# Weight loads issued from other places, a shorter setup, and two buffers for split q and k, in a four-layer transformer kernel

## The chip, the cores and the metric

One core of one Trainium2 chip runs the whole program. The metric is the device time of one execution in microseconds. A core has five engines that run their own instruction streams and meet at semaphores: TensorE (PE, matmuls and transposes), VectorE (DVE), ScalarE (ACT), GpSimd (POOL) and SyncE (SP, which here only issues DMAs). ScalarE and GpSimd issue DMAs too; each issue is an instruction in the order of its engine.

## The reference

Activations `x` are 16 sequences (batches) of 128 tokens by 128 features. Eight blocks follow each other, each added to `x` after a layer norm of its input:

```
x = x + L0_xattn(_layernorm(x), ctx, ...)   # linear attention, 16 heads; q and k: relu, / softplus(scale), cubed, renormed
x = x + L0_ffn(_layernorm(x), ...)          # causal attention (16 heads of 8), then 8 experts, top 2 of them
x = x + L1_xattn(_layernorm(x), ctx, ...)   # cross attention, q from x, k and v from ctx
x = x + L1_ffn(_layernorm(x), ...)          # 8 experts, top 1
x = x + L2_xattn(_layernorm(x), ctx, ...)   # cross attention with an additive mask
x = x + L2_ffn(_layernorm(x), ...)          # 8 experts, top 1
x = x + L3_xattn(_layernorm(x), ctx, ...)   # 16 heads of 64, q and k normalised
x = x + L3_ffn(_layernorm(x), ...)          # dense, int8 weights
```

## The kernel before

**Stages.** The setup (`setup_dve`, `setup_act`); the linear attention (`lin_*`, some 20 to 82 us); three times an attention and a routed expert stage (`attn_*` and `routed_*` with `lay` = 0, 1, 2); then `attn3_*` and `out_*`. The attention of `lay` 0 is that of `L0_ffn`, those of 1 and 2 are `L1_xattn` and `L2_xattn`. Each engine has a function of its own for each stage, so the order of work on an engine is the order written there.

**The attention pipeline.** `pipeline` calls `body(s)` for steps c = -4 to 16. In step c TensorE works on several batches at once: it transposes the normalised x of batch c+3 (`transpose_x`, L179) and projects it (L187, or L190 and L191); transposes the split q and k of batch c+2 (`transpose_q`, L200, `transpose_k`, L208); computes the scores of batch c+1 by rows (L234), whose row maximum VectorE takes (L586, or L580); and for batch c the scores by columns (L255), the subtraction of the maximum (`transpose_max`, L243, and L264) and probabilities times v (`probs_v`, L276). For batch c-1 it transposes the heads and the output (L286, L294) and multiplies by the output weights (`out_project`, L301).

**Splitting.** To have precise scores from bf16 matmuls, q and k of a batch are split into three bf16 parts, laid side by side in `qs` and `ks` (128 x 1024 each). GpSimd does that: `split_k`, `keep_v` (which copies v into `vaug`) and `split_q` for batch c+3 (v: c+2). ScalarE then copies the transposes out of PSUM (`keep_qT` L393, `keep_kT` L397; in layer 0 VectorE does the second, L572). `qs` and `ks` are single buffers: `split_k(s)` waits until the transposes of batch s-1 are done (`kt_ready`), `split_q` likewise (`qt_ready`).

**Residual.** `out_project` writes a part of bank 7; VectorE adds the bias (`residual`, L618, semaphore `y_done`), and `transpose_max` of the next step, which writes the same bank, waits for `y_done`.

**Gathers.** A routed stage leaves its rows in HBM (`rows_in`). GpSimd fetches them by indirect DMA (L492 two for each batch ahead of layer 1; L508 one each ahead of layer 2 and 3), and VectorE adds them to x (L500, L516). The first four batches are fetched at the end of `routed_pool`, the others in steps of the next attention: for layer 1 one pair a step in steps -4 to 7, for layer 2 six in step -4 and two in each of the three steps after. In layer 2 the last eight batches are collected in one go at the end of step 1.

**Weights.** ScalarE issues them: `lin_w` first; after `lin_act` the three of layer 0's experts and the attention weights of layers 1 and 2; and `load_layer(n)` ahead of the attention of layer n (w1, w3, b1, b2; before layer 2 also three arrays of layer 3). SyncE fills `rows_in` with zeros after the ctx loads of the linear attention.

## Time and profile before

| | us |
|---|---|
| runs | 1175.23, 1179.03, 1181.37; median 1179.03 |
| profiled execution | 1175.09, span of its instructions 1173.3 |
| TensorE busy | 913.1 (78% of the span) |
| VectorE, GpSimd, ScalarE busy | 747.5, 662.8, 630.9 |
| mean granted TensorE clock | 0.897 of full speed |

Rows of a timeline give the start and the length of an instruction in us, its engine and line, the operation, what it writes and reads, and in brackets how long the engine had been idle before and what released it. A row with "q" behind the engine (ACTq) is the issue of a DMA. Starts of neighbouring instructions on one engine may lie closer than their lengths, since they overlap; what an instruction takes from a busy engine is the distance of the starts.

### The profile page before, as it was taken

The numbers are of one execution on the slowest core, as the hardware profiler recorded it, in microseconds if no ns is written. First come the engines' busy times: TensorE is split into PE (matmuls) and PEld (weight loads), VectorE is DVE, ScalarE is ACT, GpSimd is POOL, SyncE is SP. The second block draws the span as 40 slices with busy tenths as digits, with TensorE's granted clock in tenths as the row PEclk, the third lists the DMA queues.
The fourth block names the chain that finished last, engine by engine and source line by source line (L and its number), as shares of the span: only waits on it lengthen the run. The fifth ranks groups of instructions, "written<-read, shape, count | busy, mean of one in ns | idle before, by whom it ended". The sixth has DMA issues, their size and how long they took to land.

```text
span 1173.3 us, 30812 instructions
## 1 busy us (share of the span) xinstructions
PE 913.1 (78%) x9301; PEld 669.2 (57%) x9301; DVE 747.5 (64%) x2735; ACT 630.9 (54%) x1915; POOL 662.8 (56%) x904
## 2 busy tenths in 40 slices
PE   2645999860993888866948999759578999999868
PEld 1522556540992555646826666559245666666657
DVE  5854877862343777853447677734568777777754
ACT  2742666530552677742425666424266878787753
POOL 3754576547666888645485667355564555455510
PEclk9986999975996799977958999869789999999989
DMA  3073000001226000002270000012100000000001
GB/s 116 18 307 132 3 0 0 1 26 49 73 83 217 26 26 23 4 26 62 63 289 13 8 9 3 18 51 67 45 21 6 10 9 4 9 9 8 1 2 36
DMA packets 50354, 54.90 MB, mean 47 GB/s; under 512 B 7248, under 2 KB 43600, under 8 KB 49232
## 3 DMA queue, kind: packets, MB, share of 16 engines
q1 hardware_dynamic: 39840, 29.01, 7.8%
q10 hardware_dynamic: 6320, 16.30, 3.7%
q0 software_dynamic: 4096, 8.40, 2.2%
q8 instruction: 48, 0.79, 0.3%
q14 instruction: 50, 0.41, 0.1%
HBM read 34.02 MB, written 19.66 MB: 46 GB/s over the span
## 4 chain that ended last, share of the span: by engine, by line
PE 44%; DVE 15%; POOL 15%; issue 11%; ACT 9%; DMA 2%; SPq 1%; ACTq 1%; POOLq 0%; DVEq 0%
PE bank L1483 7%; PE bank L1039 6%; PE bank L1049 5%; ACT shared L1613 4%; PE bank L217 3%; PE bank L1502 3%; POOL rows_in L1368 3%; DVE shared L580 3%; PE bank L276 2%; POOL qs L699 2%; POOL ks L699 2%; PE bank L1511 2%; POOL grouped L508 2%; PE bank L286 1%; DVE ss L1706 1%
## 5 line engine op out<-in xcount | busy, mean ns | idle before, releaser
L407 ACT ACTIVATE shared<-bank 128x512 f32<-128x512 f32 x192 | 104.2, 595 | 47.0 <-PE bank L264 45.0
L1381 POOL TENSOR_TENSOR shared<-early,one 128x512 f32<-128x512 f32 x85 | 88.2, 1040 | 68.5 <-PE bank L1039 68.5
L1797 POOL TENSOR_TENSOR shared<-shared,rec 128x512 f32<-128x512 f32 x64 | 78.7, 1246 | 74.5 <-DVE rec L1691 74.5
L1613 ACT ACTIVATE shared<-bank,m 128x128 f32<-128x128 f32 x256 | 90.8, 381 | 50.8 <-DVE m L1686 50.7
L586 DVE TENSOR_REDUCE m<-bank 128x4 f32<-128x512 f32 x128 | 82.0, 682 | 35.8 <-PE bank L234 35.4
L699 POOL TENSOR_TENSOR ks<-qkv,one 128x384 bf16<-128x384 f32 x96 | 69.5, 724 | 50.4 <-PE bank L208 31.4
L1791 POOL TENSOR_TENSOR early<-early 128x1024 f32<-128x1024 f32 x32 | 60.8, 1901 | 63.2 <-ACT early L1590 63.1
L580 DVE CUSTOM_DVE_ANT_0 shared<-bank,amf 128x128 bf16<-128x128 f32 x256 | 56.7, 286 | 30.4 <-issue 30.4
L699 POOL TENSOR_TENSOR qs<-qkv,one 128x384 bf16<-128x384 f32 x96 | 69.1, 720 | 3.8
L276 PE MATMUL bank<-shared,vaug 128*32 128x128 f32 x1536 | 63.5, 283 | 0.3 <-ACT shared L407 0.3
L1325 DVE TENSOR_SCALAR shared<-bank,b1s 128x128 f32<-128x128 f32 x92 | 28.0, 346 | 50.7 <-PE bank L1039 50.7
L393 ACT COPY shared<-bank 128x1024 bf16<-128x1024 bf16 x48 | 48.5, 1010 | 20.3 <-PE bank L200 20.2
L1613 ACT ACTIVATION_READ_ACCUMULATOR shared<-bank,m 128x1 f32 x256 | 56.3, 220 | 0.0
L1686 DVE TENSOR_REDUCE m<-bank 128x4 f32<-128x512 f32 x64 | 41.2, 685 | 20.4 <-PE bank L1502 20.2
L234 PE MATMUL bank<-shared 64*128 64x128 bf16 x768 | 40.2, 227 | 16.7 <-ACT shared L397 6.6
L1511 PE MATMUL bank<-consts,shared 128*128 128x128 f32 x256 | 38.8, 282 | 18.2 <-POOL shared L1797 18.2
L1696 DVE COPY w<-bank 128x512 f32<-128x512 f32 x64 | 42.9, 688 | 13.9 <-PE bank L1511 12.7
L1039 PE MATMUL bank<-early,shared 128*128 128x128 f32 x368 | 51.7, 286 | 0.0
L234 PEld LDWEIGHTS bank<-shared 64*128 64x128 bf16 x768 | 23.5, 97 | 46.8 <-issue 28.3
L179 PE MATMUL bank<-consts,xn 128*128 128x128 f32 x48 | 17.1, 357 | 42.5 <-DVE xn L549 16.1
L1049 PE MATMUL bank<-w,shared 128*128 x368 | 48.9, 276 | 0.2
L1368 POOL DMA_INDIRECT rows_in<-early,slot x32 | 31.2, 974 | 31.2 <-DVE slot L1271 22.7
(349 smaller groups left out, 2805.0 us busy)
## 6 DMA issues: line engine op xcount, KB each, us to landing
rows_in<-w SPq DMA_DIRECT2D x4, 2048.0 KB, 14.5
rows_in<-shared SPq DMA_DIRECT2D x85, 64.0 KB, 1.6
ctx<-in_ctxT SPq DMA_DIRECT2D x64, 64.0 KB, 1.8
early<-in_w ACTq DMA_DIRECT2D x2, 2048.0 KB
w<-in_w ACTq DMA_DIRECT2D x2, 2048.0 KB
early<-in_w ACTq DMA_DIRECT2D x3, 1024.0 KB, 17.9
early<-rows_in SPq DMA_DIRECT2D x46, 64.0 KB, 1.8
extra<-rows_in SPq DMA_DIRECT2D x39, 64.0 KB, 1.7
```

Of the source, the lines that this page charges most:

```text
L276: mm = nc.tensor.matmul(K.pO[32 * a:32 * a + 32, u * T:(u + 1) * T], K.vaug[:, s.par, unit_head(u, a), :], K.pt[:, u % 2, a * T:(a + 1) * ...
L407: nc.scalar.activation(K.pt[:, u % 2, :], K.pC[u % 2][:, :], ACT.Exp).then_inc(K.exp_done, 1)
L580: op = nc.vector.tensor_tensor_reduce(K.masked[:, u, a, :], K.pS[u % 2][:, a * T:(a + 1) * T], K.amf[:, 0, :], 1.0, 3.0 * NEG, ALU.add, AL ...
L586: nc.vector.reduce_max(unit_max(K, u), K.pS[u % 2][:, :].rearrange("p (a k) -> p a k", a=G), AX.X).then_inc(K.smax_done, 1)
L699: return nc.gpsimd.tensor_tensor(out, x, one.to_broadcast(list(x.shape)), ALU.mult)
L1039: mm = nc.tensor.matmul(hidden_bank(K, j, hb), K.w1t[:, j % 2, hb * T:(hb + 1) * T], F.xtT[:, j % 2, :], start=True, stop=True)
L1049: mm = nc.tensor.matmul(K.pY[j % 2][:, 0:D], K.th[:, j % 2, hb, :], one_of(F.w3, e, hb), start=(hb == 0), stop=(hb == F.blocks - 1))
L1368: nc.gpsimd.indirect_dma_start(K.rows_in, bass.IndirectOffsetOnAxis(ap=slot[:, b:b + 1].bitcast(U32), axis=0), K.ffn[kind].rx[:, b, :], No ...
L1381: nc.gpsimd.tensor_tensor(K.w1t[:, j % 2, :], F.w1[:, bass.ds(e, 1), :].rearrange("p a n -> p (a n)"), K.one[:, :].to_broadcast([D, 4 * T] ...
L1483: op = nc.tensor.matmul(free(f"{'QKV'[which]}{half}")[:, :], src, K.w3qkv[:, which, half * 512:(half + 1) * 512], start=True, stop=True)
L1613: op = nc.scalar.activation(K.pt[:, u % 2, a * T:(a + 1) * T], K.pS[u % 2][:, a * T:(a + 1) * T], ACT.Exp, bias=K.m[:, h:h + 1], accum_out ...
L1797: nc.gpsimd.tensor_tensor(p, p, K.rec[:, 4 * u:4 * u + 4].unsqueeze(2).to_broadcast([T, 4, T]), ALU.mult).then_inc(K.p3_ready.sem, 1)
```

## The change

1. `setup_dve` is cut in three: the preparations for later layers (`setup_columns`) follow `lin_dve`, the chain on `scale0` that ends in `consts_ready` (`setup_scale`) stands inside `lin_dve` at step -2, behind the statistics of batches 0 and 1. TensorE waits for `consts_ready` ahead of the first `project`, not ahead of everything.
2. The three expert weights of layer 0 and the attention weights of layers 1 and 2 are issued by SyncE, between `amf` and the zero fill.
3. The weights of layers 1 and 2 are issued by ScalarE inside the attention of that layer: w1 at the end of step -1, w3 of step 0, the rest of step 1 (`load_experts`).
4. `qs` and `ks` get two buffers, by the parity of the batch. `split_k` and `split_q` wait for the transposes of batch s-2.
5. `transpose_q` and `transpose_k` stand ahead of `out_project`.
6. In layer 1 `keep_v` is done by ScalarE, behind `keep_kT`, as a copy.

```diff
@@ attn_pe
-            mm = nc.tensor.transpose(K.pPb[:, j * T:(j + 1) * T], K.qs[:, j * 128:(j + 1) * 128], K.identb[:, :])
+            mm = nc.tensor.transpose(K.pPb[:, j * T:(j + 1) * T], K.qs[:, s.par, j * 128:(j + 1) * 128], K.identb[:, :])
...
+        if nx.exists():
+            transpose_q(nx)
+            transpose_k(nx)
         if pr.exists():
             out_project(pr)
...
-        if nx.exists():
-            transpose_q(nx)
-            transpose_k(nx)
         if s.exists():
             probs_v(s, 2)
             probs_v(s, 3)
...
+def load_experts(act, K, n, c):
+    F, a = K.ffn[n], K.inputs
+    if c == -1:
+        act.dma_start(F.flat.rearrange("p (e n) -> p e n", e=E), a[f"w{n}_1"].rearrange("e d h -> d e h")).then_inc(F.w_loaded, 16)
+    if c == 0:
+        act.dma_start(F.w3, a[f"w{n}_2"]).then_inc(F.w_loaded, 16)
+    if c == 1:
+        act.dma_start(F.b1, a["b1s"][n - 1]).then_inc(F.w_loaded, 16)
+        act.dma_start(F.b2.rearrange("p e d -> p (e d)"), a["b2s"][n - 1].partition_broadcast(128)).then_inc(F.w_loaded, 32)
+        if n == 2:
+            act.dma_start(K.w3qkv[:, :, :], a["w3qkv"]).then_inc(K.w3_loaded, 48)
+            act.dma_start(K.wu[:, :, :], a["wu"]).then_inc(K.w3_loaded, 16)
+            act.dma_start(K.wint[:, :].bitcast(I32), a["wint"]).then_inc(K.int_loaded, 48)
@@ attn_act
+    def keep_v(s):
+        k = s.n + k0
+        wait(act, K.kv_done, k + 1)
+        wait(act, K.pv_done, 4 * (k - 1))
+        nc.scalar.copy(K.vaug[:, s.par, :, 0:HD],
+                       K.qkv[:, s.par, 2 * D:3 * D].rearrange("p (h d) -> p h d", h=H)).then_inc(K.v_done, 1)
...
         if lay and nx.exists():
             keep_kT(nx)
+        if lay == 1 and nx.exists():
+            keep_v(nx)
...
+        if lay and s.static():
+            load_experts(act, K, lay, s.c)
@@ attn_pool
-        wait(pool, K.kt_ready, k)
+        wait(pool, K.kt_ready, k - 1)
...
-        wait(pool, K.qt_ready, k)
+        wait(pool, K.qt_ready, k - 1)
...
-        if nx.exists():
+        if lay != 1 and nx.exists():
             keep_v(nx)
@@ lin_pe
-    pe.wait_ge(K.consts_ready, 1)
     pe.wait_ge(K.consts_loaded, 16)
...
             transpose_x(n3)
+            if s.static() and s.c == -3:
+                pe.wait_ge(K.consts_ready, 1)
             project(n3)
@@ lin_dve
+        if s.static() and s.c == -2:
+            setup_scale(nc, dve, K)
         if n2.exists():
             features(n2)
@@ setup_dve
-    nc.vector.memset(K.ks[:, :], 0.0)
-    nc.vector.memset(K.qs[:, :], 0.0).then_inc(K.set_step, 1)
+    nc.vector.memset(K.ks[:, :, :], 0.0)
+    nc.vector.memset(K.qs[:, :, :], 0.0).then_inc(K.set_step, 1)
...
-    dve.wait_ge(K.rows_loaded, 16)
+    dve.wait_ge(K.set_step, 1)
+    nc.vector.memset(K.qs[:, :, :].rearrange("p n (h c) -> p (n h) c", h=H)[:, :, 6 * HD], 1.0)
+
+def setup_columns(nc, dve, K):
     dve.wait_ge(K.cols_loaded, 16)
     dve.wait_ge(K.masks_loaded, 16)
...
+def setup_scale(nc, dve, K):
+    dve.wait_ge(K.rows_loaded, 16)
     z, t = K.row("scale0"), K.sp
@@ build, sync
             sp.dma_start(K.amf[:, :, :], a["amf"]).then_inc(K.amf_loaded, 16)
+            sp.dma_start(w0_1, a["w0_1"].rearrange("e d h -> d e h")).then_inc(F0.w_loaded, 16)
+            sp.dma_start(w0_2, a["w0_2"].rearrange("e d h -> d e h")).then_inc(F0.w_loaded, 16)
+            sp.dma_start(w0_3, a["w0_3"]).then_inc(F0.w_loaded, 16)
+            for n in (1, 2):
+                sp.dma_start(K.wsmall[n][:, :, :], a["attn_w"][n]).then_inc(K.attn_w_loaded[n], 64)
             sp.wait_ge(K.zero_set, 1)
@@ build, scalar
             lin_act(nc, act, K)
-            act.dma_start(w0_1, a["w0_1"].rearrange("e d h -> d e h")).then_inc(F0.w_loaded, 16)
-            act.dma_start(w0_2, a["w0_2"].rearrange("e d h -> d e h")).then_inc(F0.w_loaded, 16)
-            act.dma_start(w0_3, a["w0_3"]).then_inc(F0.w_loaded, 16)
-            for n in (1, 2):
-                act.dma_start(K.wsmall[n][:, :, :], a["attn_w"][n]).then_inc(K.attn_w_loaded[n], 64)
             attn_act(nc, act, K, 0)
...
-            load_layer(1)
             attn_act(nc, act, K, 1)
...
-            load_layer(2)
-            act.dma_start(K.w3qkv[:, :, :], a["w3qkv"]).then_inc(K.w3_loaded, 48)
-            act.dma_start(K.wu[:, :, :], a["wu"]).then_inc(K.w3_loaded, 16)
-            act.dma_start(K.wint[:, :].bitcast(I32), a["wint"]).then_inc(K.int_loaded, 48)
             attn_act(nc, act, K, 2)
@@ build, vector
             lin_dve(nc, dve, K)
+            setup_columns(nc, dve, K)
```

On ScalarE, at the end of the linear attention (its last copy is L822) and the start of layer 0's attention (`rstd`, L371 and L373), before:

```order
L846 ACTIVATE froot<-lnr 128x2
L822 COPY lqT<-bank 128x128
L2400 DMA early<-in_w_1 128x8x256
L2401 DMA early<-in_w_2 128x8x256
L2402 DMA early<-in_w_3 128x2048
L2404 DMA attn_w<-in_attn_w 128x512 x2
L371 ACTIVATE lnv<-mv,eps 128x1
L373 ACTIVATE rs<-lnv 128x1
```

and after, where the same functions have other line numbers:

```order
L874 ACTIVATE froot<-lnr 128x2
L850 COPY lqT<-bank 128x128
L387 ACTIVATE lnv<-mv,eps 128x1
L389 ACTIVATE rs<-lnv 128x1
L395 ACTIVATE lnv<-var,eps 128x1
```

The five loads between the last copy and the first statistics are gone from ScalarE.

On TensorE, in a step of layer 0, from the subtraction of the maximum to the second half of `probs_v`, before:

```order
L255 MATMUL bank<-shared 128x128 x8
L264 MATMUL bank<-mT,sel 128x128 x8
L301 MATMUL bank<-attn_w,oT 128x128
L200 MATMUL bank<-identb,qs 128x128 x8
L208 MATMUL bank<-identb,ks 128x128 x8
L276 MATMUL bank<-shared,vaug 32x128 x8
```

and after:

```order
L255 MATMUL bank<-shared 128x128 x8
L264 MATMUL bank<-mT,sel 128x128 x8
L200 MATMUL bank<-identb,qs 128x128 x8
L208 MATMUL bank<-identb,ks 128x128 x8
L301 MATMUL bank<-attn_w,oT 128x128
L276 MATMUL bank<-shared,vaug 32x128 x8
```

The output projection L301 moved behind the sixteen transposes; only L276 stands between it and the next step's L243.

On VectorE, behind `sel` in the setup, before (the seven rows to L2029 prepare later layers, L2033 is the first of the scale chain, L873 the first statistics):

```order
L2017 CAST sel<-consts 128x2048
L2022 TENSOR_SCALAR bqs<-rows 128x128 x2
L2023 TENSOR_SCALAR qn<-cols 128x1
L2024 TENSOR_SCALAR qn<-cols 128x1
L2026 TENSOR_SCALAR pcol<-mcol 128x16
L2027 TENSOR_SCALAR pcol<-mcol 128x16
L2029 MEMSET qs 128x16
L2033 TENSOR_SCALAR shared<-rows 128x128
```

and after:

```order
L2047 CAST sel<-consts 128x2048
L2049 MEMSET qs 128x32
L901 BN_STATS bn<-x 128x6
L902 MEMSET spare 128x1
L903 BN_AGGR mv<-bn 128x2
L901 BN_STATS bn<-x 128x6
L902 MEMSET spare 128x1
L903 BN_AGGR mv<-bn 128x2
L2070 TENSOR_SCALAR shared<-rows 128x128
```

The preparations are gone from there, and the statistics of two batches stand ahead of the scale chain.

## Rows read from the trace of the kernel before

**Rows 1.** Windows: from:to, length; busy us of each engine (instructions); clock; DMA; GB/s

```profile
77.00:94.00 17.00, 2.64 (x8) 1.79 (x8) 3.77 (x20) 1.57 (x7) 1.52 (x3) 0.51 1.01 374
94.00:125.00 31.00, 22.01 (x200) 10.86 (x199) 18.71 (x55) 11.41 (x31) 16.97 (x31) 0.72 0.15 59
125.00:225.00 100.00, 98.04 (x1387) 58.87 (x1385) 79.48 (x266) 63.78 (x158) 70.21 (x134) 1.00 0.00 1
...
381.00:470.00 89.00, 72.61 (x1144) 50.48 (x1146) 67.69 (x213) 61.40 (x128) 77.77 (x136) 0.92 0.09 25
...
655.00:721.00 66.00, 65.15 (x932) 45.88 (x927) 48.63 (x392) 44.20 (x95) 42.98 (x87) 1.00 0.02 7
```

The engines stand in the order PE, PEld, DVE, ACT, POOL.

**Rows 2.** Timeline of the setup, VectorE and TensorE

```profile
8.47 1.16 DVE L2017 CAST sel<-consts 128x2048 bf16<-128x2048 f32 x1
...
11.92 0.20 DVE L2033 TENSOR_SCALAR shared<-rows 128x128 f32<-128x128 f32 x1
...
18.25 0.29 DVE L873 BATCH_NORM_STATS2 bn<-x 128x6 f32<-128x128 f32 x1
...
18.80 0.29 DVE L873 BATCH_NORM_STATS2 bn<-x 128x6 f32<-128x128 f32 x1
...
20.67 0.63 PE L774 MATMUL bank<-lin_w,ctx 128*128 128x128 f32 x2
```

**Rows 3.** Timeline between the linear attention and layer 0

```profile
80.64 8.99 ACTq L2402 DMA_DIRECT2D early<-in_w  x1
...
82.19 0.18 DVE L530 BATCH_NORM_AGGREGATE mv<-bn 128x2 f32<-128x6 f32 x1
...
91.90 0.29 ACT L371 ACTIVATE lnv<-mv,eps 128x1 f32<-128x1 f32 x1 [13.03 <-issue]
```

**Rows 4.** Layer 1: timeline of its start and a step; landing of L492's gathers

```profile
359.57 1.02 ACTq L2392 DMA_DIRECT2D b2s<-in_b2s  x1
...
373.74 0.25 POOL L707 CAST ks<-pcol 128x16 bf16<-128x16 f32 x1 [0.89 <-DVE qkv L565]
...
439.67 0.40 POOL L699 TENSOR_TENSOR vaug<-qkv,one 128x128 f32<-128x128 f32 x1
...
440.03 0.82 POOL L699 TENSOR_TENSOR qs<-qkv,one 128x384 bf16<-128x384 f32 x1
...
444.96 0.27 POOL L707 CAST ks<-pcol 128x16 bf16<-128x16 f32 x1
...
452.89 0.26 POOL L707 CAST ks<-pcol 128x16 bf16<-128x16 f32 x1
...
DMA to landing us min/median/max: 2.4/2.5/6.8
```

**Rows 5.** Timeline of TensorE in layer 1's last steps, without gathers

```profile
476.46 0.40 PE L234 MATMUL bank<-shared 64*128 64x128 bf16 x8 [0.90 <-ACT shared L397]
...
483.53 0.40 PE L234 MATMUL bank<-shared 64*128 64x128 bf16 x8 [0.75 <-issue]
```

**Rows 6.** Timeline: a collect of layer 1, and step 1 of layer 2

```profile
368.82 0.35 DVE L500 SCALAR_TENSOR_TENSOR x<-extra,x 128x128 f32<-128x128 f32 x1
...
631.38 4.62 DVE L516 SCALAR_TENSOR_TENSOR x<-grouped,top_p,x 128x128 f32<-128x128 f32 x8
...
638.16 0.61 PE L234 MATMUL bank<-shared 64*128 64x128 bf16 x8 [2.93 <-DVE m L580]
```

**Rows 7.** Timeline of a step of layer 0, around the output projection

```profile
169.67 0.49 PE L301 MATMUL bank<-attn_w,oT 128*128 128x128 f32 x2
169.99 0.61 PE L200 MATMUL bank<-identb,qs 128*128 128x128 bf16 x8
...
170.46 0.29 DVE L618 TENSOR_TENSOR yb<-bank,rows 128x128 f32<-128x128 f32 x1
...
170.98 0.64 PE L276 MATMUL bank<-shared,vaug 128*32 128x128 f32 x16
171.55 0.23 PE L243 MATMUL bank<-identb,m 128*128 128x128 bf16 x1
```

More of the change, by code:

```diff
@@ L207, in transpose_k @@
         for j in range(H // 2):
-            mm = nc.tensor.transpose(K.pTb[:, j * T:(j + 1) * T], K.ks[:, j * 128:(j + 1) * 128], K.identb[:, :])
+            mm = nc.tensor.transpose(K.pTb[:, j * T:(j + 1) * T], K.ks[:, s.par, j * 128:(j + 1) * 128], K.identb[:, :])
         mm.then_inc(K.kt_ready, 1)
@@ L703, in split_k @@
         wait(pool, K.kv_done, k + 1)
-        wait(pool, K.kt_ready, k)
+        wait(pool, K.kt_ready, k - 1)
         if lay:
-            nc.gpsimd.tensor_copy(K.ks[:, :].rearrange("p (h c) -> p h c", h=H)[:, :, 6 * HD],
+            nc.gpsimd.tensor_copy(K.ks[:, s.par, :].rearrange("p (h c) -> p h c", h=H)[:, :, 6 * HD],
                                   batch(K.pcol[lay], s.n).to_broadcast([T, H]))
-        kb = K.ks[:, :].rearrange("p (h b w d) -> p h b w d", h=H, b=4, w=2)
+        kb = K.ks[:, s.par, :].rearrange("p (h b w d) -> p h b w d", h=H, b=4, w=2)
         c = Chain(pool, K.ksplit_step, k, 3)
@@ L716, in split_q @@
         wait(pool, K.q_done, k + 1)
-        wait(pool, K.qt_ready, k)
-        q = K.qs[:, :].rearrange("p (h b d) -> p h b d", h=H, b=8)
+        wait(pool, K.qt_ready, k - 1)
+        q = K.qs[:, s.par, :].rearrange("p (h b d) -> p h b d", h=H, b=8)
         c = Chain(pool, K.qsplit_step, k, 3)
@@ L2027, in setup_dve @@
     nc.vector.tensor_scalar(K.pcol[2][:, :, 0], K.mcol[:, 1, :], NEG, 2.0, ALU.mult, ALU.mult)
-    dve.wait_ge(K.set_step, 1)
-    nc.vector.memset(K.qs[:, :].rearrange("p (h c) -> p h c", h=H)[:, :, 6 * HD], 1.0)
+def setup_scale(nc, dve, K):
+    dve.wait_ge(K.rows_loaded, 16)
     z, t = K.row("scale0"), K.sp
@@ L2104, in build @@
         K = Names()
-        K.rows_in = rows_in
+        K.rows_in, K.inputs = rows_in, a
         K.x = sb("x", [T, B, D])
@@ L2171, in build @@
         K.xn, K.qkv = sb("xn", [T, D]), sb("qkv", [T, 2, 3 * D])
-        K.qs, K.ks = sb("qs", [T, H * 64], BF16), sb("ks", [T, H * 64], BF16)
+        K.qs, K.ks = sb("qs", [T, 2, H * 64], BF16), sb("ks", [T, 2, H * 64], BF16)
         K.qt = shared[:, 0:1024].bitcast(BF16).rearrange("p (c j q) -> p c j q", c=2, j=8)
@@ L2385, in _ @@
         def _(act):
-            def load_layer(n):
-                F, w2 = K.ffn[n], w1_2
-                act.dma_start(F.flat.rearrange("p (e n) -> p e n", e=E), a[f"w{n}_1"].rearrange("e d h -> d e h")).then_inc(F.w_loaded, 16)
-                act.dma_start(w2, a[f"w{n}_2"]).then_inc(F.w_loaded, 16)
-                act.dma_start(b1s[:, n - 1, :], a["b1s"][n - 1]).then_inc(F.w_loaded, 16)
-                act.dma_start(b2s[:, :, :].rearrange("p e d -> p (e d)"), a["b2s"][n - 1].partition_broadcast(128)).then_inc(F.w_loaded, 32)
             act.dma_start(K.lin_w[:, :, :], a["lin_w"]).then_inc(K.lin_w_loaded, 48)
```

## The prediction

> **What bounds the kernel now.** I read the busy time by windows first, one window a stage, and then, where a window shows a hole or another limit, the timeline of the engines there. A mean over the span says little, since the change touches places whose limits differ [rows 1]:
>
> - the attention of layer 0 (125 to 225 us) and of layer 2 (655 to 721): TensorE is busy 98 and 99% at full clock. It is the bound; GpSimd has slack there.
> - the attention of layer 1 (381 to 470): TensorE 82%, GpSimd 87%, and what is missing from 100% are the short gaps that each of its gathers and chain links brings. GpSimd is the bound, and TensorE waits for the split q.
> - 77 to 94 us, between the linear attention and layer 0: TensorE is busy 2.6 of 17 us and all engines are idle while the DMA share is 1.01. A single engine holds the chain: ScalarE, which issues five weight DMAs, the third of which takes 8.99 us to issue, before it computes the first `rstd` [rows 3].
> - the start: TensorE's first projection waits for a chain of small operations on VectorE [rows 2].
>
> So the question for each part is whether it removes time from one of the last three, and whether it adds time to the TensorE-bound steps.
>
> **Part 1, the setup.** Before, VectorE ends `sel` at 8.47 + 1.16 = 9.63, waits for the last small load, does seven preparations for later layers and starts the scale chain at 11.92; it reaches the first bn_stats at 18.25; TensorE's first projection comes at 20.67 [rows 2]. The added memsets (twice the columns of `ks` and `qs`) fall ahead of the wait for the constants, in which VectorE is idle, so they cost nothing. After, `stats` of two batches come first, at 9.65, each 18.80 - 18.25 = 0.55, so the scale chain starts at about 10.75 instead of 11.92: 1.17 earlier, and it ends at 17.1 instead of 18.25. More is gained behind it: what lay between 18.25 and 20.67 (stats, rstd, normalise, transpose of batch 0) no longer follows the chain but runs beside it, since TensorE now waits for the constants only ahead of `project`. First projection at 17.1 + 0.1 = 17.2 instead of 20.67: **3.5 us** saved. The later stages of this pipeline follow from `features(0)`, which follows this projection, so it is passed on whole. Bounds: 1.2 (only the chain moves) to 4. The columns and masks prepared after the linear attention take 0.6 us, under the wait for the last residual on GpSimd: nothing.
>
> **Part 2, the five weight DMAs ahead of layer 0.** Before, ScalarE starts to issue the third at 80.64 and computes rstd(0) at 91.90, while mean and variance were there at 82.19 + 0.18 = 82.37 [rows 3]. After, SyncE issues these DMAs behind its last ctx load. SyncE has nothing due there before the routed stage; it and the zero fill of `rows_in` behind them may block for 20 us unnoticed: layer 0's attention, which loads nothing, lasts past 225. The next to be late is the statistics themselves, at 82.4. Saved: 91.90 - 82.42 = **9.5 us**. Bounds: 9 to 9.6; the rows give no second waiter in that hole.
>
> **Part 3, layer 1.** Before, ScalarE issues the weights (the last, b2s, at 359.57 for 1.02 us) just as GpSimd starts its gathers, and a gather beside them takes up to 6.8 us to land, 2.5 at the median. Yet that delay is mostly not on the path: GpSimd issues ten gathers in a row before its first split, and split_k(0) at 373.74 had been waiting only 0.89 us, for qkv [rows 4]. After, the qkv is early and GpSimd goes on at once: 0.85 saved. From there the bound is GpSimd's own work per step, 452.89 - 444.96 = 7.93 [rows 4]. Moving keep_v to ScalarE takes 440.03 - 439.67 = 0.36 from it: 7.57. Eleven keep_v (batches 0 to 10) stand before the last step that waits for GpSimd: 11 x 0.36 = 4.0. Together **4.8 us**. The two buffers themselves give nothing here while GpSimd is busy all the time; in the last steps, without gathers, the period is already 483.53 - 476.46 = 7.07 and is set by another cycle: scores, exp, keep_qT, keep_kT on ScalarE, and TensorE waits 0.90 for the last [rows 5]. There keep_v follows keep_kT, so it lies outside that cycle and ahead of mT and heads; ScalarE is busy 61.4 of 89 us, so it idles 2.5 us of a step, and its 0.3 fits in. Uncovered it would cost 0.3 in each of three steps. Bounds of part 3: 3 to 5.5.
>
> **Part 4, layer weights issued inside the attention loop.** ScalarE issues w1 in step -1, w3 in step 0, the biases (and for layer 2 the three arrays of layer 3) in step 1. In layer 1 this is at most 1.5 us (b2s 1.02 [rows 4], and a small one) in a step in which GpSimd has the path: nothing. In layer 2, step 1, five issues take about 3 us; queued behind them is keep_mT, and TensorE waits for it; but that very step has a stall of 2.93 us in which TensorE waits for VectorE's eight collects [rows 6], which covers nearly all. I charge **0.3 us**, bounds 0 to 2.
>
> **Part 5, two buffers in layers 0 and 2.** Split_k no longer waits for the transposes of the batch before. TensorE-bound steps gain nothing. One place differs: GpSimd's splits of that step ran beside VectorE's eight collects, which took 4.62 / 8 = 0.57 each, where one beside a gather only took 0.35 [rows 6]. The splits now start some 2.8 us sooner and leave about half of the collects alone: 4 x 0.22 = **0.9 us** saved; bounds 0 and, if all eight run alone, 1.8. The Trainium skill ("SBUF — State Buffer", Who interferes with whom) says that a VectorE instruction with two SBUF inputs shares its second read port with GpSimd under an exclusive lock, so by that rule the collects run at full speed as soon as GpSimd is out of the way, and the sum is as I have it; it also says that splits moved beside other two-input operations slow those. The trace's 0.57 agrees with the first.
>
> **Part 6, transposes ahead of out_project.** Before, L301 is followed by the 16 transposes, eight probs_v and then transpose_max (L243), which needs `y_done`, that is L301 and VectorE's residual (L618). The transposes stood between and hid that. From L301 to L243 TensorE takes 171.55 - 169.67 = 1.88, of which the transposes are 170.98 - 169.99 = 0.99; 0.89 is left. The chain that must fit in: L301 0.49, L618 0.29, and two hand-overs, together some 0.15: 0.93 [rows 7]. So 0.04 to 0.1 of waiting per step in 32 TensorE-bound steps: I take **1.0 us lost**, bounds 0 to 3. In layer 1 it is covered by the wait for kt.
>
> **Sum:** 3.5 + 9.5 + 4.8 + 0.9 - 0.3 - 1.0 = 17.4 us less. Against the profiled execution's own time, 1175.1, that is 1157.7. This execution lies at the bottom of the runs shown (1175.2 to 1181.4, median 1179.0), and with the median it is 1161.6. I say **1160**.
>
> **Rivals.**
> *The clock comes back sooner.* The granted clock is 0.51 in the hole and 0.72 from 94 to 125 [rows 1]: over half of the ramp of layer 0 runs at the lower level. With the hole cut from 13 to 4 us, TensorE might be at 2.4 GHz earlier. Half of some 8 us of busy time there: 4 us more, 1156; with the upper bounds of parts 1, 3 and 5, 1152. Against it: the clock was already at the lower level at the end of the linear attention, before the hole. 0.15.
> *A part's gain is given back.* GpSimd-bound steps turn out ScalarE-bound once keep_v sits there (loses 4.0), or the start gains only its 1.2 (loses 2.3): 1164 to 1167. For it: 2.5 us idle a step is not much, and it lies between waits. 0.17.
> *The moved transfers collide with gathers.* Weights now fly in steps -1 to 1, when gathers do too, 6.8 instead of 2.5 us. Layer 1 uses a pair four steps, 30 us, after its gather; layer 2's last are used some 8 us after: if late by 4 us each layer, 1168. The Trainium skill ("DMA: Bandwidth & Descriptors", Queues, rings and completion order) says that each DMA engine takes turns between the queues packet by packet, so a gather never waits for the whole load. 0.05.
> *Slower.* `y_done` is the last wait in every step. If VectorE, which also waits in order, passes the delay on to keep_kT and normalise, a step can lose up to the whole length of the moved transposes, 0.45 + 0.54 = 0.99 us; over 48 steps 47 us, net +30: 1205. It outweighs the gains from 18.4 / 48 = 0.4 us a step. Against it: VectorE is busy 79 of 100 us in layer 0 [rows 1], so 1.7 us of a step are there to absorb it. 0.03.
> *It does not do what it says:* the buffers are doubled but nothing waits less. That is my forecast for layers 0 and 2 already, and costs at most the 0.9.
>
> **Numbers.** Forecast (1155 to 1164) 0.6; clock 0.15; given back 0.17; collision 0.05; slower 0.03. The range 1152 to 1169 takes in the runs' own scatter of 6 us and leaves out the slower case, the worst collision and the best clock. 0.5% is 5.9 us, about what a measurement of this kernel can tell from no change: faster 0.93, same 0.04, slower 0.03.
>
> **What would show it.** First projection at 17.2; ScalarE's first layer-0 rstd within 0.5 us of the statistics; then layer 0's steps still 8.17 long (8.3 would be part 6); first gathers of layer 1 landing in 2.5 us, steps of 7.57 while gathers run and 7.1 after; step 1 of layer 2 shorter by 1. The prediction is wrong if layer 1 stays at 7.9, if TensorE shows waits at L243's successor, or if the start moves by 1 us only.

## The result, and the profile after

The changed kernel takes 1173.0 us (median of 6 runs, 1171.1 to 1174.5) where the kernel before took 1178.4 beside it: ratio 0.9949, 95% interval 0.9925 to 0.9974. It is faster by half a per cent, 5 us; the forecast was 1160, 18 us, and the range ended at 1169. Its profiled execution has a span of 1172.7 us (before: 1173.3).

To see where the expected 17 us went, I cut each trace at eight points: the first transpose of a batch's `xn` in layer 0 (L179 on TensorE), the last such transpose in each of the three attention layers, the first gather that GpSimd issues for the next layer behind each of them, and the issue of the last store, 2.3 us before the end of the span. In the trace of the changed kernel these are (timeline: start, length, engine, line, operation, idle before):

```profile
80.50 0.45 PE L179 MATMUL bank<-consts,xn 128*128 128x128 f32 x1 [3.93 <-DVE xn L576]
...
202.36 0.33 PE L179 MATMUL bank<-consts,xn 128*128 128x128 f32 x1
...
355.39 1.01 POOL L519 DMA_INDIRECT grouped<-rows_in,slot  x1 [7.64 <-DMA rows_in<-shared]
...
475.94 0.33 PE L179 MATMUL bank<-consts,xn 128*128 128x128 f32 x1
...
585.74 1.00 POOL L535 DMA_INDIRECT grouped<-rows_in,slot  x1 [7.51 <-DMA rows_in<-shared]
...
720.00 0.33 PE L179 MATMUL bank<-consts,xn 128*128 128x128 f32 x1
...
827.88 1.00 POOL L535 DMA_INDIRECT grouped<-rows_in,slot  x1 [7.51 <-DMA rows_in<-shared]
```

The distances between such points, in us, for every kernel of this study ("attn": from the first transpose of layer 0, or the layer's first gather, to the transpose of its last batch; "tail": from there over the routing and the experts to the next layer's first gather; "rest": up to the issue of the last store):

| kernel | start | attn 0 | tail 0 | attn 1 | tail 1 | attn 2 | tail 2 | rest |
|---|---|---|---|---|---|---|---|---|
| before | 93.9 | 120.3 | 146.4 | 123.4 | 103.1 | 135.4 | 106.3 | 342.3 |
| after | 80.5 | 121.9 | 153.0 | 120.6 | 109.8 | 134.3 | 107.9 | 342.5 |
| after, second trace (e8) | 80.7 | 122.7 | 147.9 | 120.7 | 109.7 | 135.1 | 107.7 | 342.5 |
| e1 start only | 80.2 | 121.4 | 146.2 | 123.4 | 103.6 | 135.2 | 106.3 | 342.4 |
| e2 order back | 80.6 | 123.1 | 148.0 | 119.9 | 104.3 | 134.0 | 105.4 | 342.2 |
| e3 one buffer | 80.6 | 120.7 | 146.1 | 120.3 | 110.6 | 134.8 | 107.8 | 342.5 |
| e4 keep_v on GpSimd | 80.7 | 122.8 | 146.9 | 124.2 | 110.5 | 135.1 | 107.7 | 342.5 |
| e5 order back in step 13 | 80.5 | 122.3 | 147.1 | 120.8 | 104.5 | 134.1 | 107.0 | 343.1 |
| e6 order back, one buffer | 80.6 | 122.5 | 148.6 | 119.0 | 102.3 | 133.3 | 105.5 | 342.2 |
| e7 order back, weights ahead | 81.7 | 122.9 | 147.9 | 120.2 | 104.6 | 133.9 | 105.1 | 341.9 |
| e9 start and keep_v | 81.1 | 121.9 | 149.2 | 119.3 | 102.2 | 135.4 | 106.2 | 342.5 |
| e10 split_k waits | 82.1 | 122.8 | 149.0 | 121.8 | 107.3 | 135.3 | 107.6 | 342.6 |
| e11 e6, transposes ahead in step 13 | 81.2 | 121.9 | 149.0 | 119.1 | 108.9 | 133.2 | 112.5 | 342.3 |

Read the first two lines against each other. The start gained 13.4 us, as forecast. Layer 1 gained 2.8, layer 2 gained 1.1. All of it but 0.6 us is given back: the three tails, at which the prediction did not look, cost 6.6, 6.7 and 1.6 us more, and layer 0 cost 1.6. In the tails of layers 0 and 1 the same instructions run on TensorE; what differs most is the granted clock. Windows of the changed kernel (from:to, length, then busy us of PE, PEld, DVE, ACT and POOL with instructions, clock, DMA share, GB/s), the last one in the tail of layer 1:

```profile
112.01:194.27 82.26, 81.49 (x1154) 48.41 (x1150) 71.16 (x210) 53.55 (x130) 58.19 (x108) 1.00 0.00 1
399.35:453.31 53.96, 45.67 (x764) 31.84 (x764) 51.17 (x141) 41.44 (x92) 47.48 (x78) 1.00 0.13 37
496.00:511.00 15.00, 15.00 (x146) 11.19 (x146) 6.59 (x26) 6.18 (x14) 0.00 (x0) 0.54 0.01 1
```

Fifteen us of TensorE busy without a gap, at 1.2 GHz for nearly all of them (0.50 is that level, 1.00 is 2.4 GHz). The second window, seven steps of layer 1, shows something else: VectorE is busy 51.2 of 54 us (95%), where it was busy 67.7 of 89 (76%) [rows 1], with the same instructions. That is not by itself a loss: e6, the fastest kernel below, is busy 50.7 of 52.9 us in the same seven steps.

Of layer 0's 1.6 us 1.0 lies in its third and fourth step. The setup is shorter, but the clock comes back later behind the first transpose: before, TensorE was at the lower level for 17 us from there, in the changed kernel for 24 (first trace) and 27 us (second). So the rival by which the clock comes back sooner did not come true.

### The profile page after: what moved, and what is told of

It is laid out like the page before. It is cut to its first block, busy times and chain, and to the rows that moved or that the text cites. A ratio compares the mean times of both kernels' runs of the same rounds, so it can differ in the third digit from the quotient of the medians.

```text
span 1172.7 us, 30807 instructions
## 1 busy us (share of the span) xinstructions
PE 923.9 (79%) x9301; PEld 674.1 (57%) x9301; DVE 776.5 (66%) x2735; ACT 633.8 (54%) x1931; POOL 660.4 (56%) x888
## 4 chain that ended last, share of the span: by engine, by line
PE 44%; DVE 17%; POOL 15%; issue 10%; ACT 9%; DMA 2%; SPq 2%; POOLq 0%; DVEq 0%; ACTq 0%
PE bank L1513 7%; PE bank L1069 6%; PE bank L1079 4%; ACT shared L1643 4%; PE bank L217 3%; PE bank L1532 3%; POOL rows_in L1398 3%; DVE shared L607 3%; PE bank L276 2%; POOL grouped L535 2%; PE bank L1541 2%; POOL qs L726 2%; POOL ks L726 1%; PE bank L286 1%; POOL grouped L519 1%
## 5 line engine op out<-in xcount | busy, mean ns | idle before, releaser
L613 DVE TENSOR_REDUCE m<-bank 128x4 f32<-128x512 f32 x128 | 82.1, 683 | 19.6 <-PE bank L234 18.9
L276 PE MATMUL bank<-shared,vaug 128*32 128x128 f32 x1536 | 65.2, 289 | 0.3 <-ACT shared L430 0.3
L234 PE MATMUL bank<-shared 64*128 64x128 bf16 x768 | 40.8, 229 | 13.4 <-issue 5.0
L1162 ACT ACTIVATE shared<-bank,b1s 128x128 f32<-128x128 f32 x92 | 28.9, 364 | 37.2 <-PE bank L1069 37.2
```

The costliest lines, as they stand in the source:

```text
L276: mm = nc.tensor.matmul(K.pO[32 * a:32 * a + 32, u * T:(u + 1) * T], K.vaug[:, s.par, unit_head(u, a), :], K.pt[:, u % 2, a * T:(a + 1) * ...
L613: nc.vector.reduce_max(unit_max(K, u), K.pS[u % 2][:, :].rearrange("p (a k) -> p a k", a=G), AX.X).then_inc(K.smax_done, 1)
```

## Experiments

Two theories for the loss. **A:** the attention as changed loses it, by its new order or by the earlier splits. **B:** the tails' clock only depends on when they are reached, and any kernel with the shorter start would show it.

### The start alone (e1), and each other part taken back (e2 to e4)

e1 takes everything back but the start: the setup, and layer 0's weights on SyncE.

> The changed kernel with only its start kept: the shorter setup and the five weight DMAs of layer 0 on SyncE; the transposes stand behind out_project again, split_k and split_q wait for the batch before again, keep_v of layer 1 is GpSimd's, and the weights of layers 1 and 2 are issued ahead of their attention. Theory A (the loss behind the start, 8 us up to the first gather of layer 1, comes from the reordered attention: TensorE waits for y_done, VectorE is slowed by GpSimd's splits, and the gaps bring the lower clock into the tails): TensorE's first transpose of layer 0 stays at 80.5, the steps of layer 0 are 8.17, the tail runs at full clock up to its last steps as in the kernel before, and the time is 13 us under the kernel before, 1165 us, ratio 0.989. Theory B (the lower clock in the tails of layers 0 and 1 has nothing to do with the order of the attention; it comes with the moment at which the tail is reached): the tail stays at the lower clock and the time is 1169 us, ratio 0.992.

Measured: 1165.9 us, ratio 0.9889 (0.9856 to 0.9922). Theory A's numbers, to the microsecond: the tails are those of before, and so are the steps. B is out. So parts 1 and 2 came true alone, and the rest of the change, which should have given 4 us more, took 7 away.

e2 puts the transposes back behind `out_project`, in all steps:

```diff
-        if nx.exists():
-            transpose_q(nx)
-            transpose_k(nx)
         if pr.exists():
             out_project(pr)
...
+        if nx.exists():
+            transpose_q(nx)
+            transpose_k(nx)
         if s.exists():
             probs_v(s, 2)
```

> The changed kernel with transpose_q and transpose_k back behind out_project, all else as changed. Theory A1 (the order is what costs: out_project later by the transposes makes residual, normalise and transpose_max late): steps of layer 0 at 8.17 instead of 8.25, normalise of layer 1 starts earlier and the last steps of layer 1 go from 7.5 back to 7.1; 3 to 5 us under the changed kernel, 1169 us, ratio to the kernel before 0.992. Theory A2 (the buffers cost: GpSimd's split_k of the next batch runs beside VectorE's normalise, which takes 1.43 us instead of 0.34 in layer 1, whatever the order): normalise stays above 1 us and the time stays within 1.5 us of the changed kernel, ratio 0.994 to 0.996.

Measured: 1162.3, ratio 0.9863 (0.9828 to 0.9897), more than A1 expected: the order costs 10.7 us. The table shows where: tail 1 is 104.3 instead of 109.8, tail 2 is 105.4 instead of 107.9, layer 1 0.7 shorter. A1's places were partly wrong: layer 0's steps stayed at 8.24 (mean of ten; 8.23 in the changed kernel, 8.17 before).

e3 keeps the order and undoes the second buffer:

```diff
-        wait(pool, K.kt_ready, k - 1)
+        wait(pool, K.kt_ready, k)
...
-        wait(pool, K.qt_ready, k - 1)
+        wait(pool, K.qt_ready, k)
```

> The changed kernel with split_k and split_q waiting for the transposes of the batch before again, so that the second buffer gives nothing; the transposes stay ahead of out_project. Theory A2 (contention by the splits that start early): normalise of layer 1 back at 0.34 us, the small max operations of layer 0 back at 0.17, steps of layer 0 at 8.17 to 8.2; 2 to 4 us under the changed kernel, 1170 us, ratio 0.993. Theory A1 (the order costs): within 1 us of the changed kernel, or above it by 1, ratio 0.995 to 0.996.

Measured: 1167.1, ratio 0.9902 (0.9870 to 0.9934), 5.9 us under the changed kernel where A2 had 2 to 4. Layer 0's steps are 8.16, as before the change: it is the buffers, not the order, that lengthen them. Normalise in layer 1 came down to 0.51 us, not to 0.34, but the steps there stayed at 7.70, and tail 1 stayed at 110.6. So A1 and A2 are both true, for different places.

e4 gives `keep_v` of layer 1 back to GpSimd.

> The changed kernel with keep_v of layer 1 on GpSimd again. If GpSimd's own work bounds layer 1 while it gathers: steps of 7.71 + 0.36 = 8.07, 11 of them, and nothing given back later: 4 us over the changed kernel, 1177 us, ratio 0.998. If ScalarE's cycle bounds the last steps of layer 1 instead, these go from 7.5 to 7.2 (1 us back): 3 us over the changed kernel. If layer 1 is bound by VectorE's slowed normalise in all steps, the steps stay 7.7 and the time stays at 1173, ratio 0.995.

Measured: 1174.7, ratio 0.9971 (0.9945 to 0.9996); steps of 8.07, layer 1 3.6 us longer. GpSimd bounds the steps with gathers, and in them `keep_v` on ScalarE is worth what was forecast. The median is only 1.7 us above the changed kernel's (2.6 by the ratios), not 4; the spread of the runs (1167.9 to 1181.1) doesn't tell the two apart.

### What makes the tails long (e5 and e11)

In step 13 of each layer VectorE does the residual and right behind it the nine normalises of the routed stage and their statistics; ScalarE's rstd for them stands ahead of its copy of mT, for which TensorE waits. A residual that comes late there is passed on whole. e5 puts the order back in this step alone, 3 steps of 48:

```diff
+        last = s.static() and s.c == B - 3
-        if nx.exists():
+        if nx.exists() and not last:
             transpose_q(nx)
             transpose_k(nx)
...
+        if nx.exists() and last:
+            transpose_q(nx)
+            transpose_k(nx)
         if s.exists():
             probs_v(s, 2)
```

> The changed kernel with the transposes back behind out_project in one step of each layer alone, step 13 (the last that has transposes, where VectorE does the residual and then the nine normalises of the routed stage). Theory C (the loss of the new order is made in that one step: the residual is late by the transposes, VectorE does the nine normalises behind it, the route's rstd and mT on ScalarE follow them, and TensorE idles 2.1 us for mT instead of 0.8, after which it runs 10 to 13 us at the lower clock): from the last transpose of layer 1's batches to the first gather of layer 2 104 us instead of 110, of layer 2 to layer 3 105.5 instead of 107.8, while the steady steps of layer 1 stay at 7.71 with a normalise of 1.43: 8 us or more under the changed kernel, 1164 us, ratio 0.988. Rival D (each of the 48 steps loses, and the tail only shows it): the tails stay at 110 and 107.8, and the time within 2 us of the changed kernel, ratio 0.994.

Measured: 1163.8, ratio 0.9885 (0.9862 to 0.9908); tail 1 is 104.5, layer 1's steady steps are 7.70. Theory C holds: of the 10.7 us of the order (10.1 by the ratios) 9.2 (7.5) are made in one step of each layer. (Tail 2 went from 107.9 to 107.0 only, less than C expected. And normalise in layer 1 is 0.50 in this kernel, not 1.43, with steps of 7.70 all the same.)

e11 is the converse, on e6 below: order as before the change, single buffers, and the transposes ahead in step 13 alone.

> The kernel with the order back and one buffer, in which the transposes stand ahead of out_project in step 13 of each layer alone. The converse of the run that put back this one step. Theory C (that step alone makes the loss of the tails): mT is waited for 2.1 us there, TensorE runs some 10 us at the lower clock behind it, last transpose to the first gather 109 instead of 102.3 in layer 1 and 107.5 instead of 105.5 in layer 2, all steady steps unchanged: 8 us over the run with the order back and one buffer, 1165, ratio 0.989. Rival: the tail needs the second buffer or the reordered steps too, and the time stays at 1157 to 1159, ratio 0.982.

Measured: 1165.3, ratio 0.9859 (0.9835 to 0.9883), where e6 has 1157.1: 8 us from one step of each layer by the medians, but 4.7 by the ratios, whose intervals just touch. The trace shows more than that, since the execution profiled is the slowest of the five (1172.1; the others 1160.1 to 1166.3), 14 us over e6's. Tail 1 is 108.9 (102.3), tail 2 112.5 (105.5). In tail 2 TensorE runs 12 us at the lower level, which no other trace shows there; I take the 5 us over what was expected for this execution's own. The two traces, step 13 of layer 1. First e6 (timeline; TensorE, VectorE and ScalarE in the order of time within each):

```profile
482.27 0.64 PE L264 MATMUL bank<-mT,sel 64*128 64x128 bf16 x8
...
482.84 0.80 PE L301 MATMUL bank<-attn_w,oT 128*128 128x128 f32 x2
...
483.67 0.29 DVE L645 TENSOR_TENSOR yb<-bank,rows 128x128 f32<-128x128 f32 x1 [0.94 <-PE bank L301]
...
484.21 2.13 DVE L1206 TENSOR_SCALAR early<-x,rmv,rrs 128x128 f32<-128x128 f32 x8
...
488.01 0.25 ACT L424 COPY mT<-bank 128x128 bf16<-128x128 bf16 x1
...
488.31 0.40 PE L264 MATMUL bank<-mT,sel 64*128 64x128 bf16 x8 [1.18 <-ACT mT L424]
```

Then e11 (four lines are added above, so L645 is L649, L1206 L1210, L424 L428):

```profile
482.82 0.64 PE L264 MATMUL bank<-mT,sel 64*128 64x128 bf16 x8
...
483.38 0.88 PE L200 MATMUL bank<-identb,qs 128*128 128x128 bf16 x8
...
484.54 0.44 PE L301 MATMUL bank<-attn_w,oT 128*128 128x128 f32 x2
...
485.02 0.29 DVE L649 TENSOR_TENSOR yb<-bank,rows 128x128 f32<-128x128 f32 x1 [1.76 <-PE bank L301]
...
485.56 2.14 DVE L1210 TENSOR_SCALAR early<-x,rmv,rrs 128x128 f32<-128x128 f32 x8
...
489.37 0.25 ACT L428 COPY mT<-bank 128x128 bf16<-128x128 bf16 x1
489.67 0.40 PE L264 MATMUL bank<-mT,sel 64*128 64x128 bf16 x8 [2.11 <-ACT mT L428]
...
492.32 1.08 PE L276 MATMUL bank<-shared,vaug 128*32 128x128 f32 x16
```

From L264 to the residual: 1.40 us in e6, 2.20 in e11. From L264 to the copy of mT: 5.74 and 6.55. So 0.8 us goes down the chain undiminished, and TensorE, which meanwhile has the same work, idles 2.11 instead of 1.18 us. That alone is 0.9 us. The rest of the 6.6 comes a moment later: the sixteen `probs_v` at 492.32 take 1.08 us, where sixteen take 0.65 in e6. Windows of the same stretch, e6 and then e11 (columns as above):

```profile
486.00:498.00 12.00, 10.29 (x153) 7.55 (x154) 8.76 (x37) 7.28 (x19) 0.00 (x0) 1.00 0.01 1
498.00:508.00 10.00, 4.84 (x57) 3.74 (x57) 6.41 (x32) 2.97 (x8) 6.99 (x8) 0.80 0.12 41
```

```profile
486.00:498.00 12.00, 9.33 (x87) 7.22 (x85) 7.25 (x29) 5.14 (x13) 0.00 (x0) 0.70 0.00 1
498.00:508.00 10.00, 9.30 (x110) 6.78 (x110) 5.30 (x25) 4.58 (x10) 2.03 (x2) 0.68 0.02 7
```

In 12 us e6 issues 153 matmuls and e11 87. The kernel before waited 1.1 us here, e2 0.8, e5 1.0, e6 1.2, e1 1.6, and behind these waits the clock did not fall or fell for some 3.5 us (in e1 twice); the six traces with the transposes ahead in this step waited 1.9 to 2.1, and in all of them it fell, for 10 to 14 us, in e10 twice for some 4. The Trainium skill ("TensorE: Matmul & The Clock Gate", Part 1: The HAM clock gate) says that the clock is set by how busy TensorE has been of late; the traces of layer 1 agree.

The length of this one wait does not decide alone. In step 13 of layer 0 TensorE waits 2.23 us in every kernel, the one before too, and behind it the clock did not fall in five traces (e1 to e4, e10), fell for some 3.5 us in five and for 12 to 14 in three (the changed kernel's first, e9, e11). In layer 2 the transposes ahead make the wait 1.79 instead of 0.85, and the clock held in five of six traces. So that one step makes the wait longer is shown; that it also brings the lower clock is shown for layer 1 only, by what goes together in thirteen traces.

### What the second buffer does (e6, e10)

e6 takes back the order and the wait for the buffers (both diffs above). What is left is the start, `keep_v` on ScalarE and the issue of weights in the loop.

> The changed kernel with the order back and split_k and split_q waiting for the transposes of the batch before: what is left of the change is the start, keep_v of layer 1 on ScalarE and the weights issued in the loop. Against the run with the order back alone it shows what the second buffer gives. If the buffers pay as in the traces so far: step 1 of layer 2 back from 11.05 to 13 (1.5 to 2 us lost), layer 0 and 2 steps 8.17 and 8.40 instead of 8.23 and 8.46 (28 x 0.06 = 1.7 us back), layer 1 the same 7.57: 1162 to 1163, ratio 0.987, no difference. If the slowed VectorE operations of layer 0 cost more than that, 1160, ratio 0.985.

Measured: 1157.1 (1155.9 to 1158.0), ratio 0.9819 (0.9798 to 0.9840), the fastest kernel here and 5 us better than I expected (step 1 of layer 2, which should have gone back to 13 us, takes 11.3). Against e2 the second buffer costs 5.2 us by the medians (the intervals of the ratios still touch) and 3.6 by the spans: 0.9 in layer 1, 2.0 in tail 1, 0.8 in layer 2. (In tail 1 TensorE waits 2.15 us for mT in step 12 in e2 and 1.23 in e6, and runs 6 and 3 us at the lower clock behind it.) The mechanism, in e2's second last step of layer 1 without gathers:

```profile
469.00 0.61 POOL L726 TENSOR_TENSOR ks<-qkv,one 128x256 bf16<-128x256 f32 x1
469.01 0.63 DVE L622 SCALAR_TENSOR_TENSOR mr<-m 128x16 f32<-128x16 f32 x1
...
470.11 0.28 DVE L645 TENSOR_TENSOR yb<-bank,rows 128x128 f32<-128x128 f32 x1
...
470.53 0.22 PE L243 MATMUL bank<-identb,m 128*128 128x128 bf16 x1 [0.67 <-DVE yb L645]
```

The same instruction in e6, where GpSimd still waits for the transposes at that time:

```profile
468.03 0.17 DVE L622 SCALAR_TENSOR_TENSOR mr<-m 128x16 f32<-128x16 f32 x1
```

An operation on 16 columns takes 0.63 us instead of 0.17; it started 0.01 us behind a GpSimd copy of 0.61 and ended with it. It stands on the chain maximum, m3, residual, L243, so TensorE waits 0.67: steps of 7.67 and 7.55 where e6 has 7.25 and 7.08. With one buffer GpSimd's splits could start only when the transposes were done, and that kept them off this chain. In layer 0, L622 is 0.53 on average in e2 and in the changed kernel and 0.17 or 0.18 in e3 and e6; with it go the 0.06 us a step of layer 0.

A longer delay of this kind is in the steps of layer 1 with gathers. One of them in the changed kernel:

```profile
428.10 0.94 POOL L519 DMA_INDIRECT extra<-rows_in,extra  x1 [0.31 <-issue]
...
428.69 1.43 DVE L579 TENSOR_SCALAR xn<-x,mv,rs 128x128 f32<-128x128 f32 x1
...
429.05 0.26 POOL L734 CAST ks<-pcol 128x16 bf16<-128x16 f32 x1
...
429.20 0.83 POOL L726 TENSOR_TENSOR ks<-qkv,one 128x384 bf16<-128x384 f32 x1
...
430.11 0.56 POOL L491 TENSOR_TENSOR qkv<-qkv,ks 128x128 f32<-128x128 f32 x1
430.18 0.33 PE L179 MATMUL bank<-consts,xn 128*128 128x128 f32 x1 [0.24 <-DVE xn L579]
```

Normalise takes 1.43 us instead of 0.34 and ends as GpSimd's copy ends; GpSimd's own subtraction behind it takes 0.56 instead of 0.43, beside VectorE's collects. The step is 7.71, not 7.57. The Trainium skill ("SBUF — State Buffer", Who interferes with whom) counts `tensor_scalar` from SBUF to SBUF among those that can lock the port pair against GpSimd and be locked out. The trace agrees; but VectorE started ahead of the CAST and the copy and got in only behind both.

Yet this long normalise is not what the step costs. In every kernel with `keep_v` on ScalarE but e10 some VectorE operation beside the same two GpSimd operations is as long, in e6 mostly a collect:

```profile
431.79 0.94 POOL L519 DMA_INDIRECT extra<-rows_in,extra  x1 [0.31 <-PE bank L208]
...
432.14 0.34 DVE L579 TENSOR_SCALAR xn<-x,mv,rs 128x128 f32<-128x128 f32 x1
...
432.39 1.49 DVE L527 SCALAR_TENSOR_TENSOR x<-grouped,top_p,x 128x128 f32<-128x128 f32 x1
432.74 0.27 POOL L734 CAST ks<-pcol 128x16 bf16<-128x16 f32 x1
...
432.89 0.83 POOL L726 TENSOR_TENSOR ks<-qkv,one 128x384 bf16<-128x384 f32 x1
```

In e2 too it is mostly this collect, in e7 and e9 the other collect (1.67), in e3 and e5 the addition of the residual to x (1.28 instead of 0.29). What the steps follow is GpSimd's own time. With the transposes behind `out_project` its operations keep their lengths and the steps are 7.57 (e2, e6, e7, e9). With the transposes ahead one of them is 0.13 longer and the steps are 7.70: the subtraction in the changed kernel, the 0.61 us copy (0.74) in e3 and e5. So here it is the order and not the second buffer that costs 0.13 us a step.

e10 tests the contention directly, by keeping normalise and the splits apart on the changed kernel:

```diff
         wait(pool, K.kt_ready, k - 1)
+        if lay == 1:
+            wait(pool, K.xn_ready, k0 + (s + 2).within())
```

> The changed kernel with one wait more: in layer 1 GpSimd's split_k of a batch waits until VectorE has normalised the batch behind it, so that the two never run at the same time. Contention theory (normalise takes 1.43 us instead of 0.34 because GpSimd's copies of split_k run beside it, and only therefore): normalise at 0.34 in every step; GpSimd waits 0.1 to 0.3 us for it, and gets back the 0.13 by which its own subtraction was longer: steps 7.6 to 7.8; time within 2 us of the changed kernel, 1171 to 1174, ratio 0.994. Rival (normalise is long because of the operations of its own engine or of a write to the bank beside it): it stays at 1.43, or ends as late as before.

Measured: 1172.5, ratio 0.9934 (0.9910 to 0.9957), as the contention theory has it; its steps are 7.84, a little over what it gave. Its trace:

```profile
435.25 0.94 POOL L519 DMA_INDIRECT extra<-rows_in,extra  x1 [0.31 <-issue]
...
435.76 0.47 DVE L579 TENSOR_SCALAR xn<-x,mv,rs 128x128 f32<-128x128 f32 x1
...
436.39 0.26 POOL L736 CAST ks<-pcol 128x16 bf16<-128x16 f32 x1 [0.21 <-DVE xn L579]
```

Normalise is 0.47 with the splits away. The 0.13 that is left ends with the gather's issue (435.25 + 0.94 = 436.19; 435.76 + 0.47 = 436.23), so that too seems to hold VectorE; I did not test it by itself. No operation of VectorE in these steps is over 0.5 us now but the row maxima, and the time is the same: GpSimd, which bounds the steps, now waits.

### The weights and keep_v (e7, e9), and the changed kernel again (e8)

e7 is e2 with the weights of layers 1 and 2 issued ahead of their attention. e9 is e6 with the same, that is, the start and `keep_v` alone.

```diff
-        if lay and s.static():
-            load_experts(act, K, lay, s.c)
...
+            for c in (-1, 0, 1):
+                load_experts(act, K, 1, c)
             attn_act(nc, act, K, 1)
```

> The changed kernel with the order back and the weights of layers 1 and 2 issued ahead of their attention again. If the issue in the loop gives what its place in the trace says (the gathers of layers 1 and 2 land in 2.5 us, but GpSimd issues ten of them before it splits, so 0.9 us in layer 1 and about as much in layer 2): 1164, ratio 0.988, 1 to 2 us over the run with the order back alone. If the early statistics let the ramp of a layer run ahead, 1166 to 1168. If the transfers in the loop collide with gathers, it is faster than the run with the order back alone.

> The kernel with the start of the change and keep_v of layer 1 on ScalarE, and nothing else of it: order, single buffers and the issue of the weights ahead of the attention as before. Against the run with the start alone it shows keep_v, against the run with the order back and one buffer it shows the issue in the loop. If keep_v gives 0.36 in each of the 11 steps that GpSimd bounds and costs nothing elsewhere, layer 1 steps are 7.57 and the time is 1162, ratio 0.985; the issue in the loop is then what is left to 1157, 4 to 5 us. If the issue in the loop gives 1 us only, as I predicted, this is 1158 to 1159, ratio 0.983.

Measured: e7 1164.4, ratio 0.9893 (0.9865 to 0.9921); e9 1161.7, ratio 0.9845 (0.9817 to 0.9873). Both at the first expectation. `keep_v`: from e1 to e9 layer 1 goes from 123.4 to 119.3. Issue in the loop: from e9 to e6 0.3 us in layer 1, 2.2 in layer 2; from e7 to e2 nothing beyond 0.3. By the medians it is 4.5 and 2.1 us, with intervals that overlap; that it gains anything is not shown.

The 2.2 us in layer 2 are made in its step 1, where TensorE waits for the maximum behind the eight collects. First e6, then e9 (two lines fewer above):

```profile
624.30 0.40 PE L234 MATMUL bank<-shared 64*128 64x128 bf16 x8 [2.22 <-DVE m L607]
624.62 0.65 PE L276 MATMUL bank<-shared,vaug 128*32 128x128 f32 x16
```

```profile
624.83 0.61 PE L234 MATMUL bank<-shared 64*128 64x128 bf16 x8 [2.94 <-DVE m L605]
625.37 1.08 PE L276 MATMUL bank<-shared,vaug 128*32 128x128 f32 x16
```

The collects take 4.62 us in both. But in e9 the clock falls for 6 us with the wait and in e6 it holds, and the step is 13.6 and 11.3 long. Over the thirteen traces this step is 13.6 where the clock fell for 6 us (before, e1, e9), 12.3 to 12.8 where it fell for 3 to 4 (e3, e4, e8, e10), and 11.0 to 11.4 where it held.

> The changed kernel itself once more, on the same chip as the other three, for a second trace. If the lower clock in the tail of layer 0 belongs to the changed kernel, the stretch from its last transpose to the first gather of layer 1 is 153 us again; if it is drawn anew in each execution, 146 to 148 in this one, and the runs of the kernel differ by 5 us or more among each other. Median 1173, ratio 0.995.

Measured: 1172.7, ratio 0.9947 (0.9917 to 0.9977), the first result again. Tail 1 is 109.7 again, but tail 0 is 147.9 in this trace and 153.0 in the first. So of the loss in the first trace, 5 us in tail 0 were that execution's own: TensorE was at the lower level for some 14 us there (224 to 238). Over the thirteen traces tail 0 lies between 146 and 153 with no order by edit. What decides it I did not find, and I leave it open.

## Why the prediction was wrong, by its steps

- **Part 1, right.** First projection forecast at 17.2: L801 starts at 17.14.

```profile
17.14 0.80 PE L801 MATMUL bank<-lin_w,ctx 128*128 128x128 f32 x2 [2.49 <-DVE epsr L2093]
...
78.35 0.18 DVE L557 BATCH_NORM_AGGREGATE mv<-bn 128x2 f32<-128x6 f32 x1
78.56 0.29 ACT L387 ACTIVATE lnv<-mv,eps 128x1 f32<-128x1 f32 x1 [3.57 <-DVE mv L557]
```

- **Part 2, right.** ScalarE computes the first rstd at 78.56, 0.03 behind the statistics; before it was 9.5 behind [rows 3]. Together 13.4 us against the forecast's 13.0.
- **Part 3, right by itself (4.8 forecast; 4.4 in e6), 2.8 in the changed kernel.** Steps of 7.57 came in e2, e6, e7 and e9. The changed kernel has 7.71, since part 6 makes an operation of GpSimd 0.13 longer, and, without gathers, 7.45 to 7.6 instead of 7.1, since part 5 slows the max chain. The 0.85 at the start of the layer is not seen by itself. The transfers did not collide with the gathers: these landed after 4.5 us at most, 2.6 at the median.
- **Part 4, not settled:** 0.3 lost forecast, 2.1 to 4.5 gained by the medians, inside the scatter. The earlier statistics of layer 2 did bring its first transpose forward (5.1 us behind the first gather in e6, 8.5 in e9), but the next step takes it back (12.6 and 9.3). What is left is the clock in step 1, and no run tests whether the issues have a part in it.
- **Part 5, wrong: 0.9 gained forecast, 3.6 to 5.2 lost (e6 against e2), 5.9 with the new order (e3 against the changed kernel).** The step that failed is "TensorE-bound steps gain nothing", taken as "cost nothing", with 0 as the lower bound. Of the 0.9 in the collects 0.6 was there (4.02 us for the eight instead of 4.62). That step 1 of layer 2 went from 13.6 to 11.1 in the first trace and to 12.3 in the second is not that: e6 has 11.3 with collects of 4.62, and the rest is the clock. I had the mechanism in hand, with the sentence on the two-input operations of VectorE, and used it only for the place that the splits leave, not for the place to which they go.
- **Part 6, wrong: 1.0 lost forecast, bounds 0 to 3; 10.7 measured (10.0 with one buffer, e3 against e6).** The step that failed is the product "0.04 to 0.1 of waiting per step in 32 TensorE-bound steps". For the steady step it was right: e3 has 8.16 where the kernel before has 8.17. But it was read from a middle step of layer 0 [rows 7] and put for all. Step 13 has nine normalises and the route's rstd queued behind the residual on the two engines that TensorE waits for. The slower rival named this way of passing on a delay, but asked for 0.4 us in each of 48 steps, and so got 0.03; 0.8 us in 3 steps was enough, mostly through the clock. "In layer 1 it is covered by the wait for kt" failed too, by the 0.13 us a step of GpSimd.
- **The sum of what was right.** Parts 1 to 4 without 5 and 6 are e6: 17.1 us by the spans (1156.2 against 1173.3), 21 by the medians, against the 17.5 that those parts add up to in the forecast. That the two agree so well is partly luck: the start and layer 1 gave 13.3 and 4.4 us as forecast, layer 0 and its tail lost 4.4, and tail 1, layer 2 and tail 2, of which nothing was expected, gave 3.7 back.

The kernel to keep is e6: 1157.1 us, without the second buffers and with the order of before.

## What to carry to other kernels

When an instruction is moved, cost it in the odd steps (ramps, tails, steps with extra work) apart from the steady one: look there for what is queued behind the engine that gets its input later. A buffer that lets an engine start earlier also moves its work beside other work; find by name what it will run beside, above all short operations on the critical chain of an engine that shares a port with it. And where TensorE already waits, price more waiting with what the lower clock costs behind it.

## What the runs showed of the hardware

- A VectorE `tensor_scalar` of 128x128 f32 in SBUF took 0.34 us by itself and 1.43 beside two GpSimd operations in a row; it did not get in between them. A collect, with two inputs in SBUF, took 1.49 instead of 0.34 in the same place (e6), and a `scalar_tensor_tensor` on 16 columns 0.63 instead of 0.17 beside one GpSimd copy. The busy shares don't tell whether this costs time: VectorE is 95% busy in the changed kernel and 96% in the fastest.
- In the tail of layer 1 an idle time of TensorE of 2.1 us instead of 1.2 was followed by 1.2 GHz for some 13 us (e11). Of the 6.6 us that this tail lost the longer wait itself is 0.9. The same wait of 2.23 us in layer 0 was followed by anything from 0 to 14 us at that level, in thirteen traces.
- Whether the clock falls in the tail of layer 0 differs between executions of one kernel and moves the time by 5 us (153.0 and 147.9).
